# Keeping x1 node-major in DRAM scratch instead of a transposed state in SBUF

## What was changed

`state` and both ways through it are gone. x1 is stored node-major into DRAM (`x1_dram`) by SP, and loaded again in the gated stage (as `g_x1`) and in the convolution stage (`c_x1`). The final h, features on the partitions, goes into a second DRAM tensor (`h_dram`). TensorE no longer transposes x1 in the attention stage. In the first step of a set TensorE transposes x1 instead of h, ScalarE copies the result into h, and hn_hi and hn_lo are made from x1 in SBUF. The GpSimd additions of x1 and h are gone; in the convolution stage VectorE adds x1 to the transposed h. TensorE waits for that addition (y1_done) before it reuses the bank, and VectorE waits for the stores where it reuses x1.

```diff
 # attention: SP
-                wait_count(sp, y_done, s - U + 1)
-                sp.dma_start(x_in[:, u, :, :], x_view[:, bass.ds(s * TILES, TILES), :]).then_inc(x_loaded[u], 16)
+                if live(it, u, 0):
+                    wait_count(sp, y_done, s - U + 1)
+                    sp.dma_start(x_in[:, u, :, :], x_view[:, bass.ds(s * TILES, TILES), :]).then_inc(x_loaded[u], 16)
+                if live(it, u, LAG_STORE):
+                    n, q = s - LAG_STORE, (u - LAG_STORE) % 2
+                    sp.wait_ge(x1_done, n + 1)
+                    sp.dma_start(x1_dram[bass.ds(n, 1), :, :].rearrange("o p c -> (o p) c"),
+                                 x1[:, q, :, :].rearrange("p i d -> p (i d)")).then_inc(x1_out[q], 16)
...
+            for q in range(2):
+                sp.wait_ge(x1_out[q], 16 * GROUPS // 2)
 # attention: TensorE and ScalarE
-                if live(it, u, LAG_TURN):
-                    n, q = s - LAG_TURN, (u - LAG_TURN) % 2
-                    pe.wait_ge(x1_done, n + 1)
-                    wait_count(pe, x1t_done, n)
-                    for i in range(TILES):
-                        mm = pe.transpose(psum[:, B_X1, i * 128:(i + 1) * 128], x1[:, q, i, :], ident[:, :])
-                    mm.then_inc(x1_mm, 1)
...
-                    act.copy(state[:, bass.ds(n * COLS, COLS)], psum[:, B_X1, :]).then_inc(x1t_done, 1)
 # attention: VectorE
-                    wait_count(dve, x1_mm, n - 1)
+                    if not isinstance(it, int):
+                        dve.wait_ge(x1_out[q], it * (16 * U // 2) + 16 * ((u - LAG_NORM) // 2))
+                    elif n >= 2:
+                        dve.wait_ge(x1_out[q], 16 * (n // 2))
 # gated: SP
+            def store(g, k):
+                sp.wait_ge(h_done, k * SET_SLOTS + (SET_SLOTS - G + g + 1))
+                sp.dma_start(h_dram[bass.ds(k * G + g, 1), :, :].rearrange("o p c -> (o p) c"), h[:, g, :])\
+                  .then_inc(h_out[g], 16)
             for g in range(G):
-                sp.dma_start(h[:, g, :], state[:, g * COLS:(g + 1) * COLS]).then_inc(h_loaded[g], 16)
+                load(g, 0)
             with sp.Fori(1, SETS) as k:
                 for g in range(G):
-                    sp.wait_ge(state_done, k * G + (g - G + 1))
-                    sp.dma_start(h[:, g, :], state[:, bass.ds((k * G + g) * COLS, COLS)]).then_inc(h_loaded[g], 16)
+                    sp.wait_ge(hn_lo_done, k * SET_SLOTS + (g + 1 - SET_SLOTS))
+                    load(g, k)
+                for g in range(G):
+                    store(g, k - 1)
+            for g in range(G):
+                store(g, SETS - 1)
+            for g in range(G):
+                sp.wait_ge(h_out[g], 16 * SETS)
 # gated: GpSimd (flush is gone, slot as before but for its first wait)
-                    pool.wait_ge(hn_mm, s)
+                    pool.wait_ge(hn_hi_done, s)
 # gated: TensorE
-                        mm = pe.transpose(psum[:, B_HN, i * 128:(i + 1) * 128], h[:, g, i * 128:(i + 1) * 128], ident[:, :])
+                        src = x1[:, g, i, :] if k is not None else h[:, g, i * 128:(i + 1) * 128]
+                        mm = pe.transpose(psum[:, B_HN, i * 128:(i + 1) * 128], src, ident[:, :])
 # gated: ScalarE
+                    if k is not None:
+                        if not (isinstance(k, int) and k == 0):
+                            act.wait_ge(h_out[g], k * 16)
+                        act.copy(h[:, g, :], psum[:, B_HN, :])
+                        act.copy(hn_hi[:, g % 2, :, :], x1[:, g, :, :]).then_inc(hn_hi_done, 1)
+                    else:
...
 # gated: VectorE
-                    dve.tensor_tensor(hn_lo[:, g % 2, :, :].rearrange("p i d -> p (i d)"), psum[:, B_HN, :],
+                    src = x1[:, g, :, :].rearrange("p i d -> p (i d)") if k is not None else psum[:, B_HN, :]
+                    dve.tensor_tensor(hn_lo[:, g % 2, :, :].rearrange("p i d -> p (i d)"), src,
 # convolution: SP
-                    wait_count(sp, y1_mm, s - 1)
-                    sp.dma_start(y1t[:, u % 2, :], state[:, bass.ds(s * COLS, COLS)]).then_inc(y1_loaded[u % 2], 16)
+                    wait_count(sp, y1_done, s - 1)
+                    sp.dma_start(ht[:, u % 2, :], h_dram[bass.ds(s, 1), :, :].rearrange("o p c -> (o p) c"))\
+                      .then_inc(y1_loaded[u % 2], 16)
+                    sp.dma_start(flat(x1[:, u % 2, :, :]), x1_dram[bass.ds(s, 1), :, :].rearrange("o p c -> (o p) c"))\
+                      .then_inc(y1_loaded[u % 2], 16)
 # convolution: TensorE
-                    wait_count(pe, x2_done, s)
+                    wait_count(pe, y1_done, s)
 # convolution: ScalarE
-                        op = act.activation(x2[:, u % 4, i, :], psum[:, B_T1, cols(i)], ACT.Identity,
+                        op = act.activation(x2[:, u % 4, i, :], y1[:, u % 2, i, :], ACT.Identity,
 # convolution: VectorE
-                    moments_of(LN0, lambda i: psum[:, B_T1, cols(i)])
+                    wait_count(dve, x2_done, s - 1)
+                    dve.tensor_tensor(y1[:, u % 2, :, :].rearrange("p (c b) d -> p c b d", c=KC),
+                                      psum[:, B_T1, :].rearrange("p (c b d) -> p c b d", c=KC, b=GB),
+                                      x1[:, u % 2, :, :].rearrange("p (b c) d -> p c b d", b=GB),
+                                      ALU.add).then_inc(y1_done, 1)
+                    dve.wait_ge(y1_done, s + 1)
+                    moments_of(LN0, lambda i: y1[:, u % 2, i, :])
```

More of the change, by code:

```diff
@@ L40, in adj_resnorm_d4_kernel @@
         psum = top.enter_context(nc.psum_tensor("psum", [128, 8, 512], F32))
-        state = keep("state", [128, GROUPS * COLS])
+        x1_dram = nc.dram_tensor("x1_dram", [GROUPS, 128, COLS], F32, kind="Internal").ap()
+        h_dram = nc.dram_tensor("h_dram", [GROUPS, 128, COLS], F32, kind="Internal").ap()
         ident = keep("ident", [128, 128])
@@ L91, in attention_layer @@
     KC, N, D, GB, TILES, COLS, GROUPS = (env[k] for k in ("KC", "N", "D", "GB", "TILES", "COLS", "GROUPS"))
-    state, ident, adj_t, qk, v, x_view, SCORE = (env[k] for k in ("state", "ident", "adj_t", "qk", "v", "x_view", "SCORE"))
+    x1_dram, ident, adj_t, qk, v, x_view, SCORE = (
+        env[k] for k in ("x1_dram", "ident", "adj_t", "qk", "v", "x_view", "SCORE"))
     adj_n, adj_t_hi, adj_sq_hi, bias_cols, ones = (
@@ L204, in slot @@
                     sp.dma_start(bias_cols[:, 5:6], t["L3_gnn_phi1_b"].rearrange("(p o) -> p o", o=1)).then_inc(rest_loaded, 16)
-            run(sp, slot, 0)
+            run(sp, slot, LAG_STORE)
             sp.wait_ge(rest_loaded, 16 * 5)
+            for q in range(2):
+                sp.wait_ge(x1_out[q], 16 * GROUPS // 2)
         @block.gpsimd
@@ L339, in _ @@
             pe.matmul(psum[:, B_QK, 0:D], qk_t[:, 0, :], qk_t[:, 1, :], start=True, stop=True).then_inc(qk_mm, 1)
-            run(pe, slot, LAG_TURN, weights)
+            run(pe, slot, LAG_OUT, weights)
         @block.scalar
@@ L374, in _ @@
             act.dma_start(v[:, :], t["L0_gnn_v"]).then_inc(v_loaded, 16)
-            run(act, slot, LAG_TURN)
+            run(act, slot, LAG_S)
         @block.vector
@@ L440, in gated_layer @@
     KC, N, D, GB, TILES, COLS, GROUPS, STEPS = (env[k] for k in ("KC", "N", "D", "GB", "TILES", "COLS", "GROUPS", "STEPS"))
-    state, ident, adj_hi, bias = (env[k] for k in ("state", "ident", "adj_t_hi", "bias_cols"))
+    x1_dram, h_dram, ident, adj_hi, bias = (env[k] for k in ("x1_dram", "h_dram", "ident", "adj_t_hi", "bias_cols"))
     wg_hi, wg_lo, ug_hi, ug_lo = (env[k] for k in ("wg_hi", "wg_lo", "ug_hi", "ug_lo"))
@@ L470, in gated_layer @@
         B_HN, B_M, B_CAND, B_GATE, B_R = 0, 1, 2, 4, 6
-        h_loaded = [sem(f"h_loaded{i}") for i in range(G)]
+        x1_loaded = [sem(f"x1_loaded{i}") for i in range(G)]
+        h_out = [sem(f"h_out{i}") for i in range(G)]
         hn_mm, m_mm, r_mm, z_mm, c_mm = (sem(n) for n in ("hn_mm", "m_mm", "r_mm", "z_mm", "c_mm"))
@@ L477, in gated_layer @@
             sem(n) for n in ("h_hi_done", "h_lo_done", "rh_hi_done", "rh_lo_done"))
-        rh_done, dif_done, inc_done, h_done, state_done = (
-            sem(n) for n in ("rh_done", "dif_done", "inc_done", "h_done", "state_done"))
+        rh_done, dif_done, inc_done, h_done = (sem(n) for n in ("rh_done", "dif_done", "inc_done", "h_done"))
         def run(eng, slot, lags):
@@ L539, in slot @@
                                        ALU.subtract).then_inc(h_lo_done, 1)
-            def middle_and_last(first, k):
-                with pool.Fori(G, SET_SLOTS - G, G) as step:
-                    for g in range(G):
-                        slot(first + step, g)
-                for g in range(G):
-                    slot(first + (SET_SLOTS - G), g)
-                    if g >= 5:
-                        flush(g - 5, k)
-            for g in range(G):
-                slot(0, g)
-            middle_and_last(0, 0)
-            with pool.Fori(1, SETS) as k:
```

(17 more changed lines are left out.)

35 lines of the change are left out of this document (18 added, 17 removed).

## What the kernel has to compute

```python
x = layernorm(x + L0(x, adj))   # masked attention: exp(8 tanh(x q k^T x^T / ...)) * adj, row-normalised, @ x @ v
x = layernorm(x + L1(x, adj))   # gated unit, 5 steps of h (start h = x):
#   m = adj @ h;  u3 = h @ u3_w.T + b
#   z = sigmoid([m m] @ w3.T + b + u3);  r = sigmoid([m m] @ w4.T + b + u3)
#   hv = tanh([m m] @ w5.T + b + (r*h) @ u5.T + b);  h = (1-z)*h + z*hv
x = layernorm(x + L2(x, adj))   # sum over powers 0..3 of adj of (adj^k @ x) @ w_k
x = layernorm(x + L3(x, adj))   # relu(x psi + b), adj^2-weighted sum, relu(phi1 [msg x] + b), phi2 + b
```

## Where the time went without the edit

| | us |
|---|---|
| median of 3 runs | 1422.81 (1422.02 to 1423.52) |
| profiled execution | 1422.5 |
| its span, first to last instruction | 1420.6 |
| attention stage (first gated load issued) | 0 to 218.08 |
| gated stage (first convolution load issued) | 218.08 to 1010.54 |
| graph-convolution stage | 1010.54 to the end |
| busy: TensorE, VectorE, ScalarE, GpSimd | 96%, 76%, 65%, 52% |

### One profiled run, no edit

How to read it: one execution, slowest core, us unless ns; L and a number is a source line. 1 busy time by engine, 2 the same in 40 slices (tenths; PEclk the granted TensorE clock), 3 DMA queues, 4 the chain that set the end, 5 groups by cost and what they waited for, 6 DMA issues and landing times. The chain is left out here.

```text
span 1420.6 us, 26916 instructions
## 1 busy us (share of the span) xinstructions
PE 1364.8 (96%) x8557; PEld 1196.3 (84%) x8557; DVE 1077.2 (76%) x2599; ACT 926.8 (65%) x1666; POOL 734.2 (52%) x716
## 2 busy tenths in 40 slices
PE   8999987999999999999999999999589999999995
PEld 7888876888888888888888888888489999999994
DVE  4888884777777777777777777777468888888874
ACT  5666655667667767767766766776346666666664
POOL 3111114666687666786666876667533333333333
PEclk9999998999999999999999999999699999999998
DMA  3111101000010000010000100000001111111101
GB/s 95 45 45 44 37 23 60 1 0 0 0 38 23 1 0 0 15 44 0 0 0 0 42 17 0 0 0 0 30 23 43 49 44 44 44 44 44 44 30 38
DMA packets 46204, 35.82 MB, mean 25 GB/s; under 512 B 3155, under 2 KB 37845, under 8 KB 46165
## 3 DMA queue, kind: packets, MB, share of 16 engines
q1 hardware_dynamic: 45732, 35.14, 7.6%
q10 hardware_dynamic: 432, 0.20, 0.1%
HBM read 10.16 MB, written 8.39 MB: 13 GB/s over the span
## 5 line engine op out<-in xcount | busy, mean ns | idle before, releaser
L532 POOL TENSOR_TENSOR rh_lo<-rh,rh_hi 128x512 fp32r<-128x512 f32 x160 | 207.2, 1295 | 228.8 <-ACT rh_hi L653 222.3
L538 POOL TENSOR_TENSOR h_lo<-h,h_hi 128x512 fp32r<-128x512 f32 x160 | 207.6, 1298 | 12.8
L667 DVE TENSOR_TENSOR psum<-psum,h 128x512 f32<-128x512 f32 x160 | 111.9, 699 | 104.8 <-ACT psum L657 104.8
L653 ACT CAST rh_hi<-rh 128x512 fp32r<-128x512 f32 x160 | 99.4, 621 | 121.1 <-DVE rh L685 121.1
L650 ACT ACTIVATE psum<-psum,bias_cols 128x512 f32<-128x512 f32 x160 | 106.0, 662 | 106.4 <-PE psum L604 106.4
L586 PE MATMUL psum<-adj_t_hi,hn_hi 128*128 128x256 f32 x640 | 171.9, 302 | 0.6 <-DVE m_lo L679 0.6
L835 POOL TENSOR_TENSOR c_rstd<-c_var_eps,c_minus_half 128x4 f32<-128x4 f32 x37 | 37.6, 1016 | 256.2 <-DVE c_var_eps L1066 256.2
L685 DVE TENSOR_TENSOR rh<-psum,h 128x512 f32<-128x512 f32 x160 | 110.6, 691 | 71.1 <-ACT psum L650 71.0
L588 PE MATMUL psum<-adj_t_hi,hn_lo 128*128 128x256 f32 x640 | 158.7, 282 | 0.0
L586 PEld LDWEIGHTS psum<-adj_t_hi,hn_hi 128*128 128x128 f32 x640 | 121.7, 190 | 1.0 <-issue 1.0
L588 PEld LDWEIGHTS psum<-adj_t_hi,hn_lo 128*128 128x128 f32 x640 | 122.0, 191 | 0.0
(11 more groups left out here) (171 smaller groups left out, 4162.8 us busy)
## 6 DMA issues: line engine op xcount, KB each, us to landing
x_in<-in_x_dram SPq DMA_DIRECT2D x32, 256.0 KB, 2.8
h<-state SPq DMA_DIRECT2D x32, 256.0 KB, 2.3
y1t<-state SPq DMA_DIRECT2D x32, 256.0 KB, 2.4
out_dram<-res SPq DMA_DIRECT2D x32, 256.0 KB, 2.3
conv_in<-in_L_gnn_weight_dram SPq DMA_DIRECT2D x1, 448.0 KB, 4.9
w_in<-in_L_gnn_w_w_dram SPq DMA_DIRECT2D x3, 128.0 KB, 4.2
adj_n<-in_adj_dram SPq DMA_DIRECT2D x1, 256.0 KB, 4.0
u_in<-in_L_gnn_u_w_dram SPq DMA_DIRECT2D x2, 64.0 KB, 3.6
```

The costliest lines, as they stand in the source:

```text
L532: pool.tensor_tensor(rh_lo[:, q, :], rh[:, q, :], rh_hi[:, q, :].bitcast(F32), ALU.subtract).then_inc(rh_lo_done, 1)
L538: pool.tensor_tensor(h_lo[:, q, :], h[:, (g - 1) % G, :], h_hi[:, q, :].bitcast(F32), ALU.subtract).then_inc(h_lo_done, 1)
L667: dve.tensor_tensor(cb, cb, hg, ALU.subtract).then_inc(dif_done, 1)
```

## A guess before measuring

TensorE, busy 96% of the span, was taken as the bound. The terms, -11.9 + 1.1 + 0.7 + 3.3 + 2.0 - 1.7 + 1.4 = -5.1 us, took the 1422.8 us median to 1417.7 us; range 1412 to 1424.

## On the chip

The edit hardly moved the run time (-0.4%).

The changed kernel takes **1417.9 us** (median of 6 runs, 1415.47 to 1418.33); the kernel before, timed beside it on the same chip, takes 1422.4 us (1421.51 to 1424.3). The ratio is 0.996, with a 95% interval of 0.9949 to 0.997. The profiled execution of the changed kernel took 1417.96 us with a span of 1416.0 us, 4.6 us less than the span of before.

The account below looks back on a forecast made before the run.

Parts of the forecast that it names:

- Attention, -11.9: Attention stage: removing x1's transposes from TensorE saves 0.44 us in each of 27 slots, -11.9 us.
- rival on the load of x: Attention stage: the new store delays the load of x, losing all 0.44 us a slot again; 1429.6 us, chance 0.04.
- First seam, +1.1: Attention to gated stage: x1's store and load through DRAM take 5.5 us in place of 4.46, +1.1 us (0.6 to 1.1).
- Gated stage, +3.3: First steps of four sets: GpSimd's cast blocks hn_lo 0.2 us a slot; 0.8 us a set, +3.3 us (0 to +6).
- Gated fill, +0.7: Start of the gated stage: the extra ScalarE instruction lies once on the bare chain, +0.7 us (0.5 to 2).
- Second seam, +2.0: Gated to convolution stage: h's store and the loads put the first transpose at 1014.6 to 1015.0, not 1012.88; +2.0 us.
- Convolution fill, -1.7: Start of the convolution: transposes wait only for addition y1, no longer for ScalarE's x2; -1.7 us (-2 to 0).
- Convolution steady, +1.4: Convolution slots: VectorE's addition y1 makes c_lo late, +0.05 us in 28 slots, +1.4 us (0 to 4).
- The sign named for it: Convolution slots: the trace would show TensorE waiting for c_lo 0.05 us a slot.
- The start, 0: Kernel start to slot 4 of the attention stage: no change, 0 us.
- no block: Gated stage: GpSimd and VectorE don't meet, or hn_lo isn't slowed, so the stage costs 0; 1414.4 us, chance 0.30.

Follow-up runs that it names:

- Run two of the hn_lo pair: The changed kernel, with GpSimd waiting in the first steps for hn_lo of the slot before it casts h_hi; 1413.08 us, ratio 0.9931.
- run one: The changed kernel, with hn_lo in the first steps taken from the PSUM bank minus hn_hi, so the output differs; 1415.48 us, ratio 0.9944.

## Looking back

### Why the prediction came out as it did

The prediction said 1417.7 us, and 1417.9 was measured. That it is within 0.2 us is luck: the sum is closer than its terms, and errors of +1.5, +1.1, -0.9, -1.0 and smaller ones cancelled. The larger terms and the path of each held; the gated fill did not.

- **Attention, -11.9:** held, -11.7, by slots of 5.70 us. With the transposes back it is gone. No rival on the load of x came true. Profiles of kernels that share this stage's code have 172.8 to 174.3 us for it, the shorter ones where the clock fell late.
- **First seam, +1.1:** measured 0.8; the store landed in 2.0 us, not 2.3. The Trainium skill's page "DMA: Bandwidth & Descriptors" says in its section on the fixed cost that the target's write receipt is most of it and HBM's the heaviest. The traces do not bear that out for the new tensors: 256 KB stores into them landed in 2.0 us, copies of 256 KB inside SBUF in 2.3 and 2.4 (kernel before); the output's stores, into DRAM too, took 2.3 to 2.4.
- **Gated stage, +3.3:** the mechanism held in each link: hn_lo at 0.69 and 1.0 us, 0.2 us a slot, the loop carrying it on, TensorE noticing late. The term was mis-sized: 2.4 us were measured (four times its 0.8 is 3.2). Sets two to four cost 0.8 us each, as reckoned, though by other numbers: eight slots make rh 1.75 us late, and the slots behind them give 0.9 us back, where 1.4 and 0.6 had been reckoned. The first set cost nothing, since three of its eight subtractions lie in the fill (0.69 us each) and the 0.9 us that the rest made was given back. By the rule "Who interferes with whom" on the Trainium skill's page "SBUF — State Buffer" each side can hold the other for a whole instruction. GpSimd's subtraction, lengthened from 1.3 to 1.62 us, agrees with the mutual part. But hn_lo, started at 411.05 while the cast's record ran to 411.50, ended at 412.04, where 411.50 + 0.69 would be 412.19: it went on 0.15 us ahead of the record's end, as in the earlier trace rows.
- **Gated fill, +0.7:** this step failed. It measured +1.8. The extra ScalarE instruction was reckoned once on the chain, and it lies there at least twice (the first three groups' transposes stand 3.1 us apart in place of 2.6, both times). And the step priced the fill's matmuls at the durations of before, where the clock rose 5 us earlier. With ScalarE's order turned, the spacing was 2.59 again, the clock as late as ever, and 12.09 us were left: 0.4 us less. With the clock as early as before it was 10.64. So most of the 1.8 us goes with the clock; how it divides can't be told exactly, since the one acts through the other, and why the clock comes back when it does stays open.
- **Second seam, +2.0:** held, +2.0, from two errors that cancelled: the store landed in 2.0 us, not 2.3, and the load took 3.1, not 2.4 to 2.8. With the loads ahead of it only 0.81 us of the 6.01 are left.
- **Convolution fill, -1.7:** held, -1.9, of which 0.3 are the clock's: it rose 0.6 us before the end of this fill, and two runs that share this fill's code, in which the clock stayed low to its end, took 15.65 and 15.67 us. No run undid the term alone.
- **Convolution steady, +1.4:** the right mechanism, 0.04 us a slot where 0.05 was said, but +0.4 in all by the profiled stretches. The sign named for it, TensorE waiting for c_lo, is not in the trace (none from 1100 to 1350 us); that the addition's place costs the slot is shown by the two runs on it. 26 slots at 0.04 are 1.0 us; the difference lies in the last slots and in what two executions differ by (390.3 to 393.6 us for this stretch in profiles of kernels that share it).
- **The start, 0:** +1.5 was measured, and it isn't the change's. The load of k_in was waited for until 4.58 us in the profile of before and until 5.12 to 5.62 us in the others, which share its code. The clock differs too: the transposes of x_in at 11.86 us took 0.60 us before, those at 12.54 us took 1.06 us after. Slot 4 began at 28.9 to 31.9 us in the others, the earliest where two projection matmuls at 8.79 us already took 1.12 us, which take 2.07 in the profiles of before and after. So 30.1 lies inside what kernels with the same start show. Why the load and the clock differ stays open.

The rival "no block" would have had 1414.4 us. Run two of the hn_lo pair, in which the block is taken away and the rest left, gave 1413.08, run one 1415.48.

### What to carry to other kernels

Where a value goes through DRAM between two stages, issue the first loads of the next stage before the last stores of this one, and let the waits for the last stores move on into the next stage: that was worth 9.6 us here, more than the whole change had brought. Price an added instruction by the wait in front of what it delays, not by the idle time of its engine: the same 0.68 us cost 0.04 or 0.60 us a slot. And a fill has a clock: before durations are taken from a trace for a stretch with idle TensorE, look at which level it had there and whether the change spreads its matmuls out, and take a second profile, since in the same code it fell at times 5 us apart.

### What the runs showed of the hardware that was not expected

- A blocked pair pays on both sides: VectorE's subtraction went from 0.69 to 1.00 us, and GpSimd's next from 1.30 to 1.62; at the start of the fill GpSimd's cast took 1.13 us in place of 0.61, with VectorE's subtraction under way.
- 256 KB stores into the scratch tensors in DRAM landed in 2.0 us, those of the output in 2.4, loads from DRAM in 2.8 to 3.1.
- With extra matmuls in the seam TensorE had full clock from 0.2 us into the fill (0.86 and 1.00 in the windows), and was at half 3.6 us behind its first transpose, when it had been busy about half of the time since.
- The clock falls at different times in the same code: in profiles of kernels that share the attention stage it fell at 194.3 to 195.5 us in six and at 200.4 and 201.1 us in two. The stage's last group took 3.78 us in the changed kernel's profile and 2.02 in each of those two.
